# The expert stage's first image expert by expert, and its last image's scores and outputs over more banks

## What was changed

In image 0 the projections run with the expert outermost, five tiles for each expert, into one accumulator per tile, so that GpSimd's addition of odd experts falls away there; the loads and splits of later experts are started every five steps in place of every step, and two of the splits move behind the router. The next image's rows are loaded between the weights of experts 4 and 5. In the last image the scores alternate between two pairs of banks, the outputs go round seven banks, and of the eight pairs of experts of a tile two (3 and 6) are weighted by ScalarE into SBUF and summed by GpSimd. The last image's result is stored tile by tile.

The diff, cut to its core:

```diff
@@ -933,6 +933,7 @@
...
     OG = E // 2
+    SCALED = (3, 6)
@@ -1018,6 +1019,26 @@
...
         x_flat = x_bank[:].rearrange("p a c -> p (a c)")
+        def score_banks(b, n):
+            return q_bank[:, 0:2, 0:HALF] if b == B - 1 and n % 2 else x_bank[:, :, 0:HALF]
+        def y_banks(b, n):
+            banks = (y_bank[:, 0], y_bank[:, 1])
+            if b == B - 1:
+                banks += (q_bank[:, 0], q_bank[:, 1], q_bank[:, 2], x_bank[:, 0], x_bank[:, 1])
+            return banks[n % len(banks)]
+        def scaled(b, n):
+            return b == B - 1 and n % OG in SCALED
+        def scaled_count(n):
+            return sum(scaled(B - 1, k) for k in range(n))
+        def added_count(n):
+            return sum(not scaled(B - 1, k) for k in range(n))
+        y_scaled = qkv[:, 0].rearrange("p t j -> p (t j)")[:, 0:7 * C].rearrange("p (k c) -> p k c", c=C)
@@ -1097,7 +1121,9 @@
...
                 for p, pieces in enumerate(PIECES):
-                    if project:
+                    if project and b + 1 == 0:
+                        expert(0, 0, p % NT, p // NT)
+                    elif project:
@@ -1121,8 +1147,15 @@
...
                 sp.dma_start(dst, src).then_inc(const_loaded, 16)
+            def load_normed(b):
+                sp.wait_ge(ssq_done, NT * b)
+                sp.wait_ge(xf_turned, NC * b)
+                sp.dma_start(h_ln[:], scratch["h2"][b]).then_inc(hl_loaded, 16)
...
                 n = e % STAGES
+                if e == STAGES + 2:
+                    load_normed(1)
@@ -1132,23 +1165,24 @@
...
                 if load_ln:
-                    sp.wait_ge(ssq_done, NT * (b + 3))
-                    sp.wait_ge(xf_turned, NC * (b + 3))
-                    sp.dma_start(h_ln[:], scratch["h2"][b + 3]).then_inc(hl_loaded, 16)
-                if not (isinstance(b, int) and b < 0):
+                    load_normed(b + 3)
+                if b == B - 1:
+                    for t in range(NT):
+                        sp.wait_ge(y_out, NT * b + t + 1)
+                        sp.dma_start(out[b].rearrange("(t p) c -> p t c", p=P)[:, t], h_res[:, t]).then_inc(y_stored, 16)
+                elif b >= 0:
...
-            step(-2, True, False)
...
                 step(b, False, b + 1 < B)
-            sp.wait_ge(y_stored, 16 * B)
+            sp.wait_ge(y_stored, 16 * (B - 1 + NT))
@@ -1164,7 +1198,10 @@
...
                     low_half(e + STAGES)
-                if e == E - 1:
+                if b == 0 and e == E - 1:
+                    pool.wait_ge(q_acc, NT * e + t + 1)
+                    pool.sem_inc(qkv_done, 1)
+                elif e == E - 1:
@@ -1181,9 +1218,27 @@
...
                             low_half(e)
+                if kind == "output" and scaled(b, n):
+                    k = scaled_count(n)
+                    for half in range(2):
+                        j = 2 * k + half
+                        pool.wait_ge(y_scale, j + 1)
+                        if k % 2 == 0 and half == 0:
+                            pool.sem_inc(y_extra, 1)
+                        else:
+                            pool.wait_ge(y_extra, j)
+                            nc.gpsimd.tensor_tensor(y_scaled[:, k // 2 % 2], y_scaled[:, k // 2 % 2], y_scaled[:, 2 + j % 4] ,
+                                                    ALU.add).then_inc(y_extra, 1)
...
                     t = n // OG
-                    pool.wait_ge(y_acc, NT * E * b + E * (t + 1))
+                    if b == B - 1:
+                        pool.wait_ge(hr_loaded, 16 * (b + 1))
+                        pool.wait_ge(y_extra, 2 * len(SCALED) * (t + 1))
+                        pool.wait_ge(y_acc, NT * E * b + 2 * added_count(n + 1))
+                        nc.gpsimd.tensor_tensor(y_odd[:, t % 2], y_odd[:, t % 2], y_scaled[:, t % 2], ALU.add).then_inc(y_merge, 1)
+                        pool.wait_ge(y_merge, t + 1)
+                    else:
+                        pool.wait_ge(y_acc, NT * E * b + E * (t + 1))
@@ -1213,15 +1268,33 @@
...
                     act.wait_ge(ex_turned, NT * b + n - 1 if n else NT * b)
-                    nc.scalar.activation(ex[:, n % 2].rearrange("p (a k) -> p a k", a=2), x_bank[:, :, 0:HALF], ACT.Exp,
+                    nc.scalar.activation(ex[:, n % 2].rearrange("p (a k) -> p a k", a=2), score_banks(b, n), ACT.Exp,
...
                 if kind == "turn_ex":
+                    if b == 0 and n == 0:
+                        act.wait_ge(o_low, E)
...
                     nc.scalar.copy(ot_hi[:, n * HALF:(n + 1) * HALF], y_bank[:, n, 0:HALF]).then_inc(ot_high, 1)
+                if kind == "output" and scaled(b, n):
+                    t, pair = divmod(n, OG)
+                    k = scaled_count(n)
+                    if n == SCALED[0]:
+                        act.wait_ge(wn_done, b + 1)
+                    act.wait_ge(y_done, NT * OG * b + n + 1)
+                    for half in range(2):
+                        j, e = 2 * k + half, 2 * pair + half
+                        first_of_tile = k % 2 == 0 and half == 0
+                        if first_of_tile and t >= 2:
+                            act.wait_ge(y_merge, t - 1)
+                        if not first_of_tile and j >= 4:
+                            act.wait_ge(y_extra, j - 3)
+                        to = y_scaled[:, t % 2] if first_of_tile else y_scaled[:, 2 + j % 4]
+                        nc.scalar.activation(to, y_banks(b, n)[:, half * C:(half + 1) * C], ACT.Copy,
+                                             scale=wn[:, t, e:e + 1]).then_inc(y_scale, 1)
@@ -1260,22 +1333,22 @@
...
             def expert(b, s, t, e):
-                n = NT * E * b + E * t + e
-                acc = qkv_odd[:, t % 2] if e % 2 else qkv[:, s, t]
+                n = NT * e + t if b == 0 else NT * E * b + E * t + e
+                acc = qkv_odd[:, t % 2] if e % 2 and b else qkv[:, s, t]
...
                         dve.wait_ge(qkv_done, NT * b)
-                    elif t >= 2:
+                    elif t >= 2 and b:
...
                 dve.wait_ge(q_done, n + 1)
-                src = q_bank[:, (E * t + e) % 3, 0:W3]
-                if e < 2:
+                src = q_bank[:, (n - NT * E * b) % 3, 0:W3]
+                if e == 0 or (e == 1 and b):
...
                 else:
-                    dve.wait_ge(q_acc, n - 1)
+                    dve.wait_ge(q_acc, n - 1 if b else n - NT + 1)
@@ -1350,8 +1423,6 @@
...
                         router_weights(2)
-                    if kind == "route" and n in (1, 2):
-                        low_halves(n)
@@ -1384,13 +1455,16 @@
...
                     router(b, s, n)
+                    if b == 0 and n == ROUTE_PARTS - 1:
+                        low_halves(1)
+                        low_halves(2)
...
                     dve.wait_ge(s_done, NT * b + n + 1)
-                    nc.vector.tensor_reduce(neg_max[:, n:n + 1], x_bank[:, :, 0:HALF], AX.XY, ALU.max, negate=True)\
+                    nc.vector.tensor_reduce(neg_max[:, n:n + 1], score_banks(b, n), AX.XY, ALU.max, negate=True)\
@@ -1415,9 +1489,11 @@
...
                     pair = n % OG
+                    if scaled(b, n):
+                        return
                     for e in range(2 * pair, 2 * pair + 2):
-                        k = NT * E * b + E * t + e
-                        src = y_bank[:, e // 2 % 2, e % 2 * C:(e % 2 + 1) * C]
+                        k = NT * E * b + (2 * added_count(n) + e % 2 if b == B - 1 else E * t + e)
+                        src = y_banks(b, n)[:, e % 2 * C:(e % 2 + 1) * C]
@@ -1442,7 +1518,7 @@
...
                 rows = slice(t * P, (t + 1) * P)
-                n = E * t + e
+                n = E * t + e if b else NT * e + t
@@ -1469,9 +1545,9 @@
...
                     pe.wait_ge(qk_low, 2 * (b + 1))
-                    pe.wait_ge(ex_done, NT * b + n)
+                    pe.wait_ge(ex_done, NT * b + n if b < B - 1 else NT * b + max(n - 1, 0))
                     for half in range(2):
-                        dst, rows, cols = x_bank[:, half, 0:HALF], slice(n * P, (n + 1) * P), slice(half * HALF, (half + 1) * HALF)
+                        dst, rows, cols = score_banks(b, n)[:, half], slice(n * P, (n + 1) * P), slice(half * HALF, (half + 1) * HALF)
@@ -1498,9 +1574,16 @@
...
                         pe.wait_ge(ot_low, 2 * (b + 1))
-                    if n >= 2:
+                    if b == B - 1 and n >= 7:
+                        if scaled(b, n - 7):
+                            pe.wait_ge(y_scale, 2 * scaled_count(n - 6))
+                        else:
+                            pe.wait_ge(y_acc, NT * E * b + 2 * added_count(n - 6))
+                    elif b < B - 1 and n >= 2:
                         pe.wait_ge(y_acc, NT * E * b + 2 * (n - 1))
-                    dst = y_bank[:, n % 2]
+                    if b == B - 1 and n == 0:
+                        pe.wait_ge(ex_done, NT * B)
+                    dst = y_banks(b, n)
...
```

(3 more changed lines are left out.)

## What the kernel has to compute

```python
h = einsum('bhid,oi,od->bho', x, weighted_sum, weight)   # 16 images, 512 tokens
h = concatenate([h, txt], axis=1)                        # 640 tokens of 256 channels
h = h + attention(layernorm(h))                          # 16 heads of 16, causal
# the expert layer, on layernorm(h); 16 experts, head size 128
w = softmax(masked(relu(xn @ sn - sigmoid(gates))))      # router: a weight per token and expert
q, k, v = (einsum('ne,neh->nh', w, einsum('nc,ech->neh', x, p)) for p in (q_proj, k_proj, v_proj))
o = softmax(q @ k.T / sqrt(128)) @ v                     # one head, not causal
out = einsum('enh,ehc->nc', einsum('ne,nh->enh', w, o), o_proj)
h = h + out
```

## The kernel as it stood

| | |
|---|---|
| median of 3 runs | 3768.61 us (3763.6 to 3768.83) |
| the profiled execution: time, span | 3770.07 us, 3768.3 us |
| mean granted TensorE clock | 0.956 of full speed |
| busy: TensorE, VectorE, ScalarE, GpSimd | 94%, 76%, 26%, 19% |
| expert stage, from its first normalising to the end | 1586.88 to 3768.3 us |
| TensorE busy in 1600 to 1640 us, granted clock | 26.93 of 40 us, 0.74 |
| TensorE busy in 2000 to 2100 us, granted clock | 100.0 of 100 us, 1.00 |
| TensorE busy in 3700 to 3720 us, granted clock | 14.02 of 20 us, 0.67 |
| TensorE busy in 3740 to 3769 us, granted clock | 20.79 of 29 us, 0.98 |

### Profiler output for the unedited kernel

One profiled execution on the slowest core, in us unless ns is written; L12 is line 12 of the kernel. 1 busy time (PEld: TensorE's weight loads), 2 busy tenths in 40 slices (PEclk: granted clock), 3 DMA queues, 4 the chain that ended last, 5 costly groups with the idle time before them and its releaser, 6 DMA issues.

```text
span 3768.3 us, 66141 instructions
## 1 busy us (share of the span) xinstructions
PE 3524.8 (94%) x24532; PEld 2939.1 (78%) x24532; DVE 2879.0 (76%) x6401; ACT 975.3 (26%) x1442; POOL 731.7 (19%) x908
## 2 busy tenths in 40 slices
PE   6888849999999999689999999999999999999997
PEld 6888824555555555379999999999999999999995
DVE  7677668888888888266777877788778777777875
ACT  2444405555555555411001101100110110011001
POOL 2434432323232323220000000000000000000000
PEclk9999959999999999789999999999999999999998
DMA  5555353344334342130000000000000000000000
GB/s 189 188 199 197 142 151 83 98 98 97 99 94 102 94 102 70 40 94 1 22 8 15 22 22 8 15 22 8 22 15 22 8 15 22 8 22 15 15 1 21
DMA packets 99448, 232.02 MB, mean 62 GB/s; under 512 B 13329, under 2 KB 53905, under 8 KB 99153
## 3 DMA queue, kind: packets, MB, share of 16 engines
q1 hardware_dynamic: 99152, 228.00, 20.7%
HBM read 153.59 MB, written 74.38 MB: 60 GB/s over the span
## 4 chain that ended last, share of the span: by engine, by line
PE 53%; DVE 3%; issue 1%; DMA 1%; ACT 0%; POOL 0%; POOLq 0%; DVEq 0%; SPq 0%
PE c_q_ps L1455 11%; PE c_q_ps L1457 11%; PE c_q_ps L1456 11%; PE c_y_ps L1506 4%; PE c_y_ps L1507 3%; PE c_y_ps L1508 3%; PE c_y_ps L1490 2%; PE c_y_ps L1485 1%; DVE c_h_res L1429 1%; PE c_x_ps L1475 1%; PE c_x_ps L1476 1%; PE c_x_ps L1477 1%; PE c_x_ps L1528 1%; PE c_x_ps L1527 1%; PE c_x_ps L1517 1%
## 5 line engine op out<-in xcount | busy, mean ns | idle before, releaser
L1455 PE MATMUL c_q_ps<-c_p_hi,c_xt_hi 128*128 128x384 f32 x2560 | 891.1, 348 | 18.7 <-DVE c_qkv_odd L1279 7.9
L1457 PE MATMUL c_q_ps<-c_p_hi,c_xt_lo 128*128 128x384 f32 x2560 | 871.0, 340 | 0.0
L1456 PE MATMUL c_q_ps<-c_p_lo,c_xt_hi 128*128 128x384 f32 x2560 | 868.0, 339 | 0.0
L713 DVE TENSOR_REDUCE b_neg_max<-b_mx_ps 128x1 f32<-128x512 f32 (+3 forms) x1536 | 684.8, 483 | 113.0 <-PE b_mx_ps L814 78.5
L680 ACT ACTIVATE b_ex<-b_st_ps 128x1024 f32<-128x1024 f32 (+1 forms) x512 | 496.6, 971 | 453.6 <-PE b_st_ps L834 443.0
L1455 PEld LDWEIGHTS c_q_ps<-c_p_hi,c_xt_hi 128*128 128x128 f32 x2560 | 486.5, 190 | 57.2 <-DVE c_p_lo L1259 17.2
L811 PE MATMUL b_mx_ps<-b_ks,b_qs 96*128 96x512 bf16 (+3 forms) x1536 | 427.7, 317 | 87.5 <-DVE b_consts_bf L706 29.8
L1456 PEld LDWEIGHTS c_q_ps<-c_p_lo,c_xt_hi 128*128 128x128 f32 x2560 | 486.9, 190 | 25.2
L1457 PEld LDWEIGHTS c_q_ps<-c_p_hi,c_xt_lo 128*128 128x128 f32 x2560 | 486.2, 190 | 0.0
L1279 DVE SCALAR_TENSOR_TENSOR c_qkv_odd<-c_q_ps,c_w,c_qkv_odd 128x384 f32<-128x384 f32 x560 | 345.2, 616 | 103.2 <-PE c_q_ps L1457 88.1
L1279 DVE SCALAR_TENSOR_TENSOR c_qkv<-c_q_ps,c_w,c_qkv 128x384 f32<-128x384 f32 x560 | 345.2, 617 | 98.3 <-PE c_q_ps L1457 95.2
(11 more groups left out here) (181 smaller groups left out, 5571.3 us busy)
## 6 DMA issues: line engine op xcount, KB each, us to landing
a_x_in<-x_t SPq DMA_DIRECT2D x16, 2048.0 KB, 9.7
s_pieces<-a_pieces SPq DMA_DIRECT2D x16, 1920.0 KB, 7.5
b_qs<-s_pieces SPq DMA_DIRECT2D x64, 240.0 KB
b_ks<-s_pieces SPq DMA_DIRECT2D x64, 240.0 KB
s_h<-a_h SPq DMA_DIRECT2D x16, 640.0 KB, 10.6
s_v<-a_v_out SPq DMA_DIRECT2D x16, 640.0 KB, 3.4
b_qs<-s_pieces SPq DMA_DIRECT2D x64, 160.0 KB
b_ks<-s_pieces SPq DMA_DIRECT2D x64, 160.0 KB
```

The lines of the kernel that those rows point to most:

```text
L713: last = nc.vector.tensor_reduce(neg_max[:, g % 2, j, to:to + 1], mx_bank[:, unit % 2, col:col + k1 - k0], AX.X, ALU.max, negate=True)
L1455: nc.tensor.matmul(dst, xt_hi[:, s, c, rows], p_hi[:, c, e], start=(c == 0), stop=False)
L1456: nc.tensor.matmul(dst, xt_hi[:, s, c, rows], p_lo[:, c, e], start=False, stop=False)
L1457: last = nc.tensor.matmul(dst, xt_lo[:, s, c, rows], p_hi[:, c, e], start=False, stop=(c == NC - 1))
```

## On the chip

New time over old: 0.9915, so faster.

The changed kernel takes 3737.70 us (median of 4 runs, 3728.90 to 3741.12) where the kernel before takes 3768.72 us (median of 4): 31.0 us less. The ratio is 0.9915, with a 95% interval of 0.9901 to 0.9928. The profiled execution took 3737.91 us, with a span of 3736.2 us.

The account below looks back on a forecast made before the run. TensorE was taken to bound the expert stage while images overlap, with savings where it waits in the first and last images: 13.5 + 4.5 + 10.5 = 28.5 us, so 3740 us, range 3732 to 3750.

Parts of the forecast that it names:

- Image 0: First image's projections: with the expert outermost the weights' load hides; 15.6 us, less 2 for a low clock, saves 13.5.
- Scores: Last image's scores: two bank pairs cut the tile interval from 4.05 to 2.9 us; four intervals save 4.5 us.
- Outputs: Last image's output matmuls: with seven banks TensorE runs through, 28.8 us in place of 39.4; saves 10.5 us.
- Tail: After the last accumulation: one GpSimd addition more, one tile stored in place of five; even.
- The strongest way to slower: First image: half the 80 projections at the lower clock add 41.6 us, making 3782; any slower outcome had chance 0.02.

## Afterwards

### Why the prediction was right

**The main cause of the outcome.** The change saves time in the three places where TensorE stood waiting. In the first image's projections 15.9 us go, since TensorE no longer waits for each expert's weights. In the last image's outputs 10.5 us go, 7.2 of them by seven PSUM banks in place of two, and in its scores 6.8 us, since a tile no longer waits for the exponential of the one before it. The sum is 33.2 us in the two profiles; the medians differ by 31.0 us. The 2.2 us between lie outside these three stretches, in work whose time scatters by more than that from run to run. The forecast was 28.5 us less, 3740 us; 3737.7 us was measured. That the total came so near is in part this scatter: two of the three terms were too small, by 4.7 us together.

**Image 0: the mechanism was right, the term too small.** The forecast said that token tile 0 runs at the pace at which weights arrive, and that five steps per expert would hide them. With the old order alone put back, the time from the first accumulation of image 0 to the first of image 1 went from 91.97 to 110.14 us. With a second load beside each from the fourth expert on, it stayed at 90.94 us. What was off is the size of the term: 15.6 us, less 2 for a clock still low at the start, made 13.5, and 15.9 was measured. The first 81 matmuls of the stretch, 13.5 steps, would take 14.0 us at the settled pace. They took 16.2 us in the changed kernel, at a mean granted clock of 0.89: 2.2 us more, much as deducted. They took 31.8 us before, at 0.77: 17.7 us more, where the forecast had 15.6. The forecast counted VectorE's accumulations, and for the first three of these TensorE's work was already done at the start; it left out that the old stretch paid for the low clock too, with TensorE busy for 21.8 us on these matmuls in place of 15.6. The rest of the stretch took 76.0 us before and 75.7 after.

**Scores: the mechanism was right, the term too small.** The forecast said that TensorE waits for the exponential to free the only pair of banks, and it gave 4.5 us: four intervals from tile to tile, of 2.9 us in place of 4.05, with TensorE at its lower clock throughout. Measured were 6.8 us, all of it in these four intervals, which took 16.24 us before and 9.45 after. With one pair put back the stretch from the first score matmul to the first of the values was 21.53 us, as before (21.51; 14.73 with two pairs). The mis-sized term is the 2.9 us, for two reasons. The first two intervals did run at the lower clock (granted 0.50) but took 5.03 us together, as only one of them holds a turning of exponentials. The other two ran at a granted clock of 0.96 and took 4.42 us. With one pair the granted clock averages 0.64 over the stretch, with gaps of 1.05 to 2.12 us before the scores of every tile but the first. With two pairs the array has fewer gaps, its matmuls come at the full rate from 5 us after the first score on (16 us with one pair), and the mean is 0.82. With one pair and filler matmuls in the gaps it is 1.00 and the stretch 18.20 us, so 3.3 us can be had by the clock alone. The Trainium skill (TensorE: Matmul & The Clock Gate, Part 1: The HAM clock gate) says that a gate sets the array's clock by how busy it has lately been, at half or full rate; the filled run agrees, 0.64 without the filler and 1.00 with it.

**Outputs: right in size, with VectorE's term too large.** The forecast put TensorE and VectorE both at 28.8 us once seven banks were there and a quarter of the weighting had moved from VectorE to ScalarE and GpSimd (the offload), and took 10.5 us off; 10.5 was measured (39.71 us to 29.17; the forecast counted from the second matmul, 39.4 us). TensorE was busy for 28.27 us and sets the time; VectorE for 24.60. The forecast did not say which half of the change does it. It is mainly the banks: seven banks without the offload took 32.54 us, the offload on two banks 39.59 us, where the kernel before took 39.71. The offload's 3.4 us come only once the banks are there. VectorE's 80 accumulations of 0.48 us add up to 38.4 us and look like the bound, but their records overlap: back to back they start every 0.39 us, and with seven banks 80 of them kept VectorE busy for 31.43 us. On two banks TensorE and VectorE each waited for the other's bank, about 1.0 us a pair of experts, though TensorE needs 0.71 (28.27 us for 40 with seven banks) and VectorE 0.79 (31.43 us for 40). The Trainium skill (Perfetto Trace Analysis, Optimization Strategy) says that a gap repeating on the engine that should be saturated can mean too little SBUF or PSUM for the next tile; the trace agrees, with 33 waits of TensorE's weight loads for an accumulation, 13.6 us in all, in the kernel before and none of that kind with seven banks.

**Tail: right, by two terms that cancel, as forecast.** The time behind the last accumulation was forecast as even, one more sum by GpSimd against the storing of one tile in place of five. It went from 4.44 to 4.36 us. On seven banks without the offload it was 2.95 us, where the one difference from before is that one tile is stored in place of five: 1.5 us less. The offload, with GpSimd's sums that end later, puts 1.4 us back. So, worth 3.4 us in the outputs, it is worth 2.0 us at the end.

**The strongest way to slower did not occur.** It was a TensorE that runs half of image 0's steps at the lower clock; image 0's projections ran at a mean granted clock of 0.96.

What stays open: how much of the 6.8 us of the scores is owed to the order of two pairs at an equal clock, and how much to the clock that they raise. The filled run splits them into 3.3 us by the clock and 3.5 us that are left, and it and the run with one pair were made once each.

### What to carry to other kernels

At the ends of a pipelined kernel, where nothing overlaps, look for work that arrives at its own pace and choose the loop order that uses each arrival the longest: with five uses of an expert per arrival in place of one TensorE no longer waited for the load, even at 160 in place of 89 GB/s. Before moving work off a busy engine, look at whether it and its producer wait for each other's buffers: on two banks the offload of a quarter gave 0.1 us, on seven 3.4 us, and the banks alone 7.2 us. Judge an engine's limit by the distance between starts of back-to-back instructions, not by their durations times their number.

### What the runs showed of the hardware

In the last image's scores with one pair of banks, gaps of 1.05 to 2.12 us between bursts of some 3 us went with a TensorE clock at its lower level (1.2 of 2.4 GHz): the granted clock was 0.52 over the first 16.25 us. Matmuls whose result nobody reads, put into these gaps and into those of the turns ahead, shortened the stretch by 3.3 us, to 18.20 us, at a granted clock of 1.00.

VectorE's accumulations of 128x256 from PSUM are recorded with 0.48 us each and start every 0.39 us where they run back to back (seven banks, no offload); 80 of them kept VectorE busy for 31.43 us, not 38.4.
